# Bilinear interaction on eight cores: all eight w chunks read ahead of the first store

### What is the reference?

```python
i_idx, j_idx = jnp.triu_indices(nf, k=1)
v_i = feature_emb[:, i_idx, :]        # (2048, 496, 64) float32
v_j = feature_emb[:, j_idx, :]
proj = jnp.einsum('bpd,pde->bpe', v_i, bilinear_W)
return proj * v_j
```

### What was edited?

Eight w_raw buffers stand in place of four, so no chunk waits for a buffer. SyncE issues the reads of all eight chunks before its loop over the stores, in the order w0, x0, w1, x1, x2, x3, w2 to w7.

```diff
@@ -44,7 +44,7 @@
     XT_STEPS = 5
-    W_RAWS = 4
+    W_RAWS = CHUNKS
     W_CHUNKS = 2
@@ -186,9 +186,6 @@
             def load_w(c):
-                if c >= W_RAWS:
-
-                    wait_for_w_lo(sp, c - W_RAWS)
                 sp.dma_start(w_raw[c % W_RAWS][:, :], w[c, :, :]).then_inc(raw_loaded[c % W_RAWS], 16)
 
@@ -200,9 +197,6 @@
             for s in range(STEPS):
                 c, t = divmod(s, TILES)
-                if t == 0 and c + W_RAWS < CHUNKS:
-                    load_w(c + W_RAWS)
-
                 sp.wait_ge(unit_done, units_through[s])
                 sp.dma_start(out_v[c, t, :, :], stage[:, s % STAGES, :]).then_inc(stored[s % STAGES], 16)
```

### Where does the old version spend its time?

How to read it: one execution, slowest core, us unless ns; L and a number is a source line. 1 busy time by engine, 2 the same in 40 slices (tenths; PEclk the granted TensorE clock), 3 DMA queues, 4 the chain that set the end, 5 groups by cost and what they waited for, 6 DMA issues and landing times.

```text
span 127.0 us, 1576 instructions; the slowest of 8 cores (124.0 to 127.0 us)
## 1 busy us (share of the span) xinstructions
PE 86.5 (68%) x492; PEld 75.1 (59%) x492; DVE 83.5 (66%) x131; ACT 84.6 (67%) x160; POOL 54.4 (43%) x62
## 2 busy tenths in 40 slices
PE   0002679888996899599769987994999689920000
PEld 0001368577995799499669966993899578600000
DVE  0070676777999499689946995997389949960000
ACT  4334843859999799989967997999579956000000
POOL 2002022550299649828972687487355730000000
PEclk9999999999999999999976999999599999998555
DMA  2999999999999999999999999999999999999940
GB/s 40 282 284 330 353 333 296 387 410 350 187 375 417 340 227 310 430 360 252 261 405 409 347 352 345 352 335 352 355 347 347 347 345 350 352 352 357 367 200 22
DMA packets 6344, 40.86 MB, mean 322 GB/s; under 512 B 704, under 2 KB 704, under 8 KB 5824
## 3 DMA queue, kind: packets, MB, share of 16 engines
q1 hardware_dynamic: 6336, 40.77, 95.2%
HBM read 8.26 MB, written 32.51 MB: 321 GB/s over the span
## 4 chain that ended last, share of the span: by engine, by line
PE 50%; ACT 14%; issue 9%; DMA 6%; DVE 5%; POOL 3%; DVEq 0%; SPq 0%; POOLq 0%; ACTq 0%
PE slot L332 40%; PE turn_bank L316 11%; DMA x_sb<-x 6%; DVE stage L374 5%; ACT xT L276 3%; ACT w_sb L286 3%; ACT xT L275 3%; ACT xT L273 2%; POOL x_parts L227 2%; ACT x_parts L263 2%; POOL w_sb L237 1%; DVEq L107 0%; SPq L192 0%; POOLq L236 0%; ACTq L270 0%
## 5 line engine op out<-in xcount | busy, mean ns | idle before, releaser
L374 DVE TENSOR_TENSOR stage<-slot,x_sb 128x928 f32<-128x928 f32 (+16 forms) x124 | 78.0, 684 | 18.0 <-PE slot L332 16.6
L332 PE MATMUL slot<-w_sb,xT 128*128 128x512 f32 (+9 forms) x368 | 78.2, 358 | 12.9 <-issue 6.4
L332 PEld LDWEIGHTS slot<-w_sb,xT 128*128 128x128 f32 x368 | 60.7, 201 | 21.0 <-issue 8.9
L237 POOL TENSOR_TENSOR w_sb<-w_raw,w_sb 64x864 fp32r<-64x864 f32 (+23 forms) x24 | 30.0, 1249 | 20.7 <-issue 14.7
L227 POOL TENSOR_TENSOR x_parts<-x_sb,x_parts 128x256 f32<-128x256 f32 x32 | 23.8, 748 | 26.9 <-ACT x_parts L263 25.4
L316 PE MATMUL turn_bank<-ident,x_parts 128*128 128x128 f32 x124 | 20.5, 291 | 12.5 <-POOL x_parts L227 12.4
L273 ACT CAST xT<-turn_bank 128x512 fp32r<-128x512 f32 (+1 forms) x32 | 18.2, 568 | 15.4 <-PE turn_bank L316 15.4
L316 PEld LDWEIGHTS turn_bank<-ident,x_parts 128*128 128x128 f32 x124 | 15.4, 149 | 15.3 <-issue 10.5
L286 ACT CAST w_sb<-w_raw 64x992 fp32r<-64x992 f32 (+30 forms) x31 | 19.0, 618 | 3.8 <-DMA w_raw<-w 3.1
L275 ACT CAST xT<-turn_bank 64x512 fp32r<-64x512 f32 (+1 forms) x32 | 18.3, 571 | 0.4
L276 ACT CAST xT<-turn_bank 64x512 fp32r<-64x512 f32 (+1 forms) x32 | 18.1, 565 | 0.4
## 6 DMA issues: line engine op xcount, KB each, us to landing
out<-stage SPq DMA_DIRECT2D x32, 992.0 KB, 13.4
x_sb<-x SPq DMA_DIRECT2D x4, 1024.0 KB, 13.1
w_raw<-w SPq DMA_DIRECT2D x8, 496.0 KB, 12.9
```

The lines of the kernel that those rows point to most:

```text
L237: nc.gpsimd.tensor_tensor(low, raw, high.bitcast(fp32), ALU.subtract).then_inc(w_lo_by_pool, 1)
L332: done = nc.tensor.matmul(slot[number % SLOTS][:, m * BANK + lo:m * BANK + hi], stacked[:, h, r:r + ROWS], w_sb[c % W_CHUNKS][:, a + lo:a ...
L374: done = nc.vector.tensor_tensor(stage[:, s % STAGES, a:b].rearrange("b (p e) -> b p e", e=E), slot[number % SLOTS][:, m * BANK:m * BANK + ...
```

### How long did it take before?

| what | value |
|---|---|
| time, median of three runs | 129.74 us |
| span of the profiled execution (slowest core) | 127.0 us |
| spans of the eight cores | 124.0 to 127.0 us |
| busy: PE, DVE, ACT, POOL | 86.5, 83.5, 84.6, 54.4 us |
| share of the 16 DMA engines held by the one queue's packets | 95.2% |
| bytes through that queue | 40.77 MB |
| HBM read, written | 8.26 MB, 32.51 MB |
| issue to landing of a store, shortest, median, longest | 6.9, 13.4, 16.0 us |
| the same for a chunk of w | 4.4, 12.9, 18.7 us |
| first and last store issued | 20.6, 113.1 us |
| DMA share and rate from 3 to 10 us | 0.99, 293 GB/s |
| VectorE's waits | 16.6 us for TensorE's products, 11.5 us for ScalarE's splits of w |

### Did it help?

With all eight chunks read ahead the kernel took 127.53 us (median of four, 127.4 to 128.07) beside 129.67 us for the kernel before (129.35 to 130.01). Some executions on eight cores fall into a slower state in which the cores of a die take longer, and the ratios here leave these out while the medians do not. The profiled execution of after has a span of 125.6 us on its slowest core (122.2 to 125.6 us over the eight), beside 127.0.

A forecast was written before the change was run, and what follows sets the result against it. The prediction took the transfer engines to bound the kernel, with no byte removed. Reading chunks 5 to 7 apart from the stores would gain 0.5 us through the rate: 129.74 - 0.5 gives 129.2 us, range 128.2 to 130.2.

The forecast's parts named there:

- What bounds the kernel: Whole kernel: transfer engines bind, share 1.00 or more between 10 and 100 us; time is bytes over rate plus both ends.
- What moves: SyncE's queue: only chunks 5, 6 and 7, 1.52 MB, move forward, right behind the first reads; chunk 4 was already ahead.
- What the move is worth: From 25 to 80 us: the same bytes apart take 54.5 us in place of 55, a gain of 0.5 us.
- mixed stretch: From 25 to 80 us in the kernel before, three reads among stores: 18.8 MB took 55 us.
- plain stores: Pure stores of 80 to 100 us, 346 GB/s, used to price 17.3 MB of stores at 49.9 us.
- The stores' delay: Store buffers: slowest landing 16.0 us becomes 20.6, while twelve buffers last about 35 us; VectorE should wait for none.
- early delay: First stores land later by about 4.6 us, 1.52 MB at 331 GB/s, which come back where the reads stood.
- The way to end slower: Early reads on eight cores at 293 GB/s, 5.2 us for 4.4: 130.5 us; slower by over 0.5% had chance 0.12.
- The range: Whole kernel's time after the change: 128.2 to 130.2 us around 129.2.

### Why was the prediction wrong?

**What bounds the kernel: right.** The forecast said that the transfer engines do, and that only bytes and rate count, which held. The bytes stayed (40.77 MB), the DMA share stayed near 1, and the time went as the rate did.

**What moves: right.** The forecast said that only chunks 5, 6 and 7, 1.52 MB, move, since chunk 4 stood ahead of the first store already, and the issues of the kernel after show it. With eight buffers but these three reads back at their old places the kernel took the time of before (ratio 0.9999, 0.9974 to 1.0023), so no part of the added buffers or of the missing wait can be told from zero.

**What the move is worth: the step that failed, by its size.** The forecast took 18.8 MB in 55 us from 25 to 80 us as the mixed stretch, priced the same bytes apart at 346 GB/s for stores and 331 for reads, and got 0.5 us. The run gave 2.1 us. The fault is in where the stretch began. Behind the reads, stores ran above 400 GB/s for some 4 to 5 us in these traces. In the kernel before, the burst that followed the early reads lay at 24 to 28 us (440 and 425 GB/s in stretches of 2 us), and all but its first microsecond was counted into the mixed stretch, where it hid part of the loss. Taken from 28 to 76 us, before moved 16.07 MB (the mean of eight stretches of 6 us is 335 GB/s), where an even 348 GB/s moves 16.70: 0.64 MB short, 1.8 us. The forecast's plain stores at 346 GB/s were also no measure of what after would do between 25 and 80 us: the burst moved with the reads to 28 to 34 us (412 GB/s), and from 25 to 80 us after ran at 353 on average, where before had 341. The reads ahead ran at 320 GB/s, slightly under the 331 assumed, a small cost in the other direction.

**The main cause of the gain.** Reads that stand among stores in the queue slow the stores ahead of them: around each of the three chunks the rate of before fell to 286, 306 and 257 GB/s over 6 us, and the bursts behind them didn't pay it all back. Store packets of 7936 B took 722 ns between 32 and 34 us, ahead of the read of chunk 5, where they took 362 ns between 28 and 30 us. After moved 0.58 MB more between 22 and 80 us on its slowest core (353 for 343 GB/s), 1.7 us of the gain. Runs that isolate it: with eight buffers as in the kernel after, but these reads among the stores again, the gain was gone (ratio 0.9999 to before). With the three chunks read ahead and once more among the stores, the kernel took 4.8 us more than before, against 4.5 us for the bytes, so the three dips cost as much as ever with a queue 1.5 MB deeper; a short queue was not the fault. With the three reads put together at one place among the stores it took the time of before (ratio 1.000, 0.9965 to 1.0034), and with six half reads at six places 0.9972 of it (0.9950 to 0.9994). So the number of turns from stores to reads doesn't set the cost. A cost that goes with the bytes read among stores fits all these runs, but no run changed those bytes while all else stayed, so the proportion itself is not shown.

**Where the loss arises.** A core alone with its queue kept full by doubled stores still had a dip at each of the three reads, 0.66 MB or 1.6 us together. The kernel before, on eight cores, was 0.64 MB short from 28 to 76 us. So a loss of that size can arise without any other core; that it is the same loss is likely but not shown, as the shape differs. The long shape, 4 to 6 us of dip and a burst of over 400 GB/s behind it, showed on two cores and on eight, and not on one. The Trainium skill, DMA: Bandwidth & Descriptors, section "Two DMAs through the same engine are not ordered", says that descriptors of one queue start in order but are pipelined, and that an engine's read side and write side are separate queues. The traces are consistent with it: store packets had grown from 362 to 722 ns before the first packet of the read behind them was recorded. They do not show the two sides apart. Which part of the chip holds them up stays open, as does why six half reads cost slightly less. The lone core is one run, with stores to a second tensor, and its three dips are unequal (0.38, 0.14 and 0.14 MB).

**The stores' delay: the conclusion right, the sum wrong.** The forecast added the early delay of 4.6 us to the longest landing of before, 16.0 us, for 20.6. The longest of after was 13.1 us, the median 11.1 for 13.4, and only the shortest rose (9.4 for 6.9). The delay fell on the first stores (the first landed 11.8 us after its issue for 7.1), while the longest wait of before belonged to a store issued at 88 us, and such late waits fell with the dips. That VectorE would wait for no store held: its waits are for TensorE's products and ScalarE's splits.

**The way to end slower: it didn't come.** The forecast feared that eight cores reading for longer would read at 293 GB/s. After read at 320 GB/s from 10 to 16 us and at 312 from 16 to 22, where before had 331 and 313.

**The range.** It held only gains up to 1.5 us because the loss in the mixed stretch was taken for 0.5. With the loss as measured from 28 us on, 1.8 us, the same sum gives 127.9 us, which is known only now that the traces have been read this way.

### What carries over to other kernels?

In a kernel bound by transfers, a DMA share of 1 doesn't mean that nothing can be won without cutting bytes: look at the rate in fine stretches, and where it dips at a read among stores, try the read ahead of the first store if the buffers fit. Here 1.5 MB of such reads cost 2 us more among the stores than ahead of them. When a mixed stretch is priced, begin it behind the burst that follows the last reads and compare like with like, or the burst pays for the loss on paper. And see how much room is left before compute takes over: with the three reads left out altogether, the DMA share was 0.86 from 45 to 80 us, and 3.8 us were saved against the kernel after where their bytes alone are worth 4.5.

### What did the runs show of the hardware?

- The even store rate is 350 GB/s on eight cores and on two, and 425 GB/s on one alone (packets of 7936 B in 365 to 370 and in 301 ns). The Trainium skill, HBM Reference, section "Specifications (TRN2)", gives about 358 GB/s as the share of each core when both of a pair stream and about 425 for one alone; the traces agree, with 348 to 353 and 425.
- Behind reads, the stores of a core ran at about 400 to 445 GB/s (stretches of 2 us) for 4 to 5 us and then fell to 350, on two cores and on eight: a rate above that share for a limited time. The traces' cores have no common clock, so it is open whether the neighbour is slow at that time.
- Reads among stores are recorded as the fastest packets of their size (3968 B in 155 ns, against 181 ns in the early reads from 20 to 22 us). What they cost appears in the stores ahead of them, not in their own rows.
